# Orders written out for all engines, first transfers two steps wide and feed-forward work by pairs, in a fused ViT tower kernel

**Profile.** One profiled execution on the slowest core, in us unless ns is written; L12 is line 12 of the kernel. 1 busy time (PEld: TensorE's weight loads), 2 busy tenths in 40 slices (PEclk: granted clock), 3 DMA queues, 4 the chain that ended last, 5 costly groups with the idle time before them and its releaser, 6 DMA issues.

```text
span 218.1 us, 3184 instructions; the slowest of 8 cores (210.2 to 218.1 us)
## 1 busy us (share of the span) xinstructions
PE 184.1 (84%) x994; PEld 149.7 (69%) x994; DVE 161.0 (74%) x240; ACT 133.7 (61%) x332; POOL 147.5 (68%) x122
## 2 busy tenths in 40 slices
PE   6379797699889796698988989898989898989974
PEld 6238484687678575587776767777777777778852
DVE  2056996964959959296969796979797786969823
ACT  2108746265654688676768667675757585769830
POOL 2000369873568969396979797979797988967500
PEclk9859999659999999889999999999999999999999
DMA  6999999400000370007301820290047000000012
GB/s 123 242 255 367 299 306 313 188 9 0 3 0 0 90 299 0 0 0 280 131 0 20 333 86 3 51 362 20 5 140 293 0 24 24 5 24 6 25 48 72
DMA packets 7015, 24.24 MB, mean 111 GB/s; under 512 B 852, under 2 KB 3030, under 8 KB 4950
## 3 DMA queue, kind: packets, MB, share of 16 engines
q1 hardware_dynamic: 6848, 23.90, 33.1%
q10 hardware_dynamic: 150, 0.13, 0.4%
HBM read 21.93 MB, written 2.10 MB: 110 GB/s over the span
## 4 chain that ended last, share of the span: by engine, by line
PE 33%; POOL 32%; ACT 12%; issue 12%; DMA 5%; DVE 3%; POOLq 0%; SPq 0%; ACTq 0%; DVEq 0%
POOL ret_prod L345 16%; POOL out_prod L356 11%; PE fold_b L568 8%; PE rec_b L409 5%; DMA xt<-x_cols 5%; PE mix_b L460 4%; PE del L568 3%; PE mix_b L552 3%; POOL key L335 3%; ACT qry L738 2%; POOL rstd L364 2%; ACT state L729 2%; PE del L460 2%; PE fold_b L447 2%; PE del L409 1%
## 5 line engine op out<-in xcount | busy, mean ns | idle before, releaser
L345 POOL TENSOR_TENSOR ret_prod<-state,key 128x1024 f32<-128x1024 f32 x30 | 59.2, 1974 | 27.4 <-ACT state L729 27.3
L356 POOL TENSOR_TENSOR out_prod<-state,qry 128x1024 f32<-128x1024 f32 x32 | 66.8, 2088 | 4.9 <-ACT qry L738 3.9
L974 DVE SCALAR_TENSOR_TENSOR upd<-del,gain_sq,key 128x1024 f32<-128x1024 f32 x32 | 40.9, 1277 | 25.1 <-PE del L409 25.1
L568 PE MATMUL fold_b<-w1g,w2g 128*128 128x257 f32 x224 | 54.4, 386 | 0.0
L568 PEld LDWEIGHTS fold_b<-w1g,w2g 128*128 128x128 f32 x224 | 41.9, 197 | 5.1
L409 PE MATMUL rec_b<-ident,ret_prod 128*128 128x128 f32 x240 | 32.8, 281 | 8.9 <-POOL ret_prod L345 8.2
L409 PEld LDWEIGHTS rec_b<-ident,ret_prod 128*128 128x128 f32 x240 | 27.2, 144 | 17.2 <-POOL ret_prod L345 13.5
L992 DVE TENSOR_REDUCE read_sum<-out_prod 128x128 f32<-128x1024 f32 x32 | 38.6, 1208 | 0.0
L985 DVE TENSOR_TENSOR state<-state,upd 128x1024 f32<-128x1024 f32 x30 | 36.6, 1221 | 1.0
L729 ACT ACTIVATE state<-state 128x1024 f32<-128x1024 f32 x30 | 31.6, 1052 | 0.0
L335 POOL TENSOR_TENSOR key<-key,nrecip 128x256 f32<-128x256 f32 x15 | 11.0, 730 | 23.2 <-DVE nrecip L961 23.2
(11 more groups left out here) (134 smaller groups left out, 260.4 us busy)
## 6 DMA issues: line engine op xcount, KB each, us to landing
w1g<-ffn_w SPq DMA_DIRECT2D x8, 1028.0 KB, 5.1
w2g<-ffn_w SPq DMA_DIRECT2D x8, 1024.0 KB, 7.8
xt<-x_cols SPq DMA_DIRECT2D x4, 512.0 KB, 11.6
x<-x_rows SPq DMA_DIRECT2D x4, 512.0 KB, 11.3
out<-h SPq DMA_DIRECT2D x16, 128.0 KB, 2.1
wk_rows<-w_k SPq DMA_DIRECT2D x1, 256.0 KB, 2.9
wv_rows<-w_v SPq DMA_DIRECT2D x1, 256.0 KB, 10.7
wq_rows<-w_q SPq DMA_DIRECT2D x1, 256.0 KB, 12.8
```

The source lines that it names most:

```text
L345: tt(ret_prod[:, h].rearrange("p (c i) -> p c i", i=BLK), state[:, (n - 1) % 2, h].rearrange("p (c i) -> p c i", i=BLK), key[:, n, h * HKE ...
L356: tt(out_prod[:, h].rearrange("p (n i j) -> p j n i", i=BLK, j=BLK), state[:, n % 2, h].rearrange("p (j n i) -> p j n i", j=BLK, i=BLK), q ...
L568: last = mm(unit_bank(u)[:, 0:DIM + 1], w2g[:, g % RING, o, h * P:(h + 1) * P], w1g[:, g % RING, o, :], start=(o == 0), stop=(o == OT - 1) ...
L974: stt(upd[:].rearrange("p (j c) -> p j c", j=BLK).rearrange("p j (n i) -> p j n i", i=BLK), del_b[h][:, 0:P].rearrange("p (n i) -> p n i", ...
```

**Starting point.**

| what | value |
|---|---|
| median of 3 runs | 218.41 us (217.53 to 226.5) |
| profiled execution: span, slowest core (core 1) | 218.1 us |
| spans of the 8 cores | 210.2 to 218.1 us |
| busy: TensorE, VectorE, ScalarE, GpSimd | 184.1, 161.0, 133.7, 147.5 us |
| granted TensorE clock, core 1 | 0.953 |
| chain that ended last | TensorE 33%, GpSimd 32%, ScalarE 12%, issue 12%, DMA 5%, VectorE 3% |
| DMA | 24.24 MB in 7015 packets |

**Computes.**

```python
# scorer: weighted input
h = tanh(x @ W1 + b1); energy = h @ W2 + b2
h = x * softmax(energy over an axis of length 1)
# recurrence over the 16 steps, on layernorm(h), 32 blocks of 8 x 8 state per lane
k, v, q = projections of layernorm(h)
for t in range(16):
    k_norm = k[t] / (norm(k[t]) + 1e-6)              # per block
    delta  = v[t] - einsum('bnij,bnj->bni', S, k_norm)
    S      = tanh(S + einsum('bni,bnj->bnij', delta, k_norm))
    Sq     = einsum('bnij,bnj->bni', S, q[t])
    out[t] = Sq * silu(Sq)
h = h + out
# grouped two-layer product, one weight pair for every two steps, no non-linearity between
h = h + (layernorm(h) @ W1[g].T + b1[g]) @ W2[g].T + b2[g]
```

**Modification.** The loops over the steps and their turn tables go. Each engine gets a straight list of calls, with its waits written between them. Semaphores that counted both halves are split into one per half. Input transfers are two steps wide at first, with waits of the issuing queue between some of them; the softmax batches change with them. Unit keys, layer-norm powers, normalised inputs, output products and stores go by pairs of steps. The squares of the keys are written in the order in which they are summed. The four large products per step (`retrieve` and `query_product`, two halves each) and the two sums `read_out` stay as they are. The first outer product is written straight into the state.

```diff
-BATCHES = [(0, 4), (4, 8), (8, 16)]
-PARTS = [(0, 1), (1, 2), (2, 4), (4, 8), (8, 10), (10, 12), (12, 14), (14, 16)]
-CHUNK = 4
+CHUNKS = [(0, 2), (2, 4), (4, 8), (8, 12), (12, 16)]
+BATCHES = [(0, 2), (2, 8), (8, 16)]
 KEYS = [(0, 1), (1, 2), (2, 4), (4, 6), (6, 8), (8, 10), (10, 12), (12, 14), (14, 16)]
...
-        outer_done, sum_done, state_new = sem("outer_done"), sem("sum_done"), sem("state_new")
+        outer_done, sum_done, state_new = sem_by_half("outer_done"), sem_by_half("sum_done"), sem_by_half("state_new")
...
+            load_weights("k", w_k)
             load_columns(0)
-            sp.dma_start(rows["v"][:], w_v).then_inc(rows_in["v"], 16)
             load_rows(0)
+            load_weights("v", w_v)
+            sp.wait_ge(rows_in["k"], 16)
+            load_weights("q", w_q)
             load_columns(1)
...
-            def unit_key(s):
-                gp.wait_ge(key_ready, key_groups_for(s))
-                gp.wait_ge(nrecip_ok, reciprocals_for(s))
-                k = key[:, s].rearrange("p (h j n) -> p h j n", h=HALVES, j=BLK)
+            def unit_keys(i):
+                lo, hi = KEYS[i]
+                gp.wait_ge(key_ready, i + 1)
+                gp.wait_ge(nrecip_ok, i + 1)
+                k = key[:, lo:hi].rearrange("p s (h j n) -> p (s h) j n", h=HALVES, j=BLK)
...
-            def layer_norm2(m):
-                gp.wait_ge(ve2_ok, m + 1)
-                tt(rstd2[:, m:m + 1], ve2[:, m:m + 1], mhalf[:], ALU.pow).then_inc(rstd2_ok, 1)
+            def inverse_deviations(p):
+                c = slice(2 * p, 2 * p + 2)
+                gp.wait_ge(ve2_ok, p + 1)
+                tt(rstd2[:, c], ve2[:, c], mhalf[:], ALU.pow).then_inc(rstd2_ok, 1)
...
-            for n in range(STEPS):
-                if has(n - 1):
-                    query_product(n - 1, 1)
...
-                if has(n + 1):
-                    retrieve(n + 1, 0)
...
+            retrieve(9, 0)
+            inverse_deviations(2)
+            retrieve(9, 1)
+            query_product(8, 0)
+            query_product(8, 1)
+            retrieve(10, 0)
+            retrieve(10, 1)
+            query_product(9, 0)
+            query_product(9, 1)
+            retrieve(11, 0)
+            inverse_deviations(3)
+            query_product(10, 0)
+            retrieve(11, 1)
+            unit_keys(7)
+            query_product(10, 1)
...
-            def feed_forward(m):
+            def feed_forward(p):
+                pe.wait_ge(xn2T_ready, p + 1)
+                pe.wait_ge(wc_ready, KT * (p + 1))
+                for i in range(2):
+                    for k in range(KT):
+                        last = mm(mix_b[:, i * DIM:(i + 1) * DIM], xn2T[:, p % 2, i, k * P:(k + 1) * P],
+                                  wc[:, p % WC_RING, k, :], start=(k == 0), stop=(k == KT - 1), skip_group_check=True)
+                last.then_inc(y_ready, 1)
...
+            fold(10, 0, 4)
+            pe.wait_ge(dT_out[1], 11)
+            retrieved(12, 0)
+            fold(10, 4, 6)
+            delta(12, 0)
+            fold(10, 6, 8)
+            pe.wait_ge(xn2T_ready, 4)
+            feed_forward(3)
+            turn_fold(10)
...
+            take_retrieved(12, 0)
+            squash(11, 1)
+            take_query(12)
+            gate(10)
+            take_part(10)
+            deviations2(9)
+            squash(12, 0)
+            take_fold(10)
...
+            outer(12, 0)
+            gated(10)
+            update(12, 0)
+            read_out(11, 0)
+            residual(10)
+            read_out(11, 1)
...
-                fn(key_sq[:, i % SQUARES_RING, 0:(hi - lo) * DIM], key_bank(i), ACT.Square).then_inc(ksq_ready, 1)
+                fn(key_sq[:, i % SQUARES_RING, 0:(hi - lo) * DIM].rearrange("p (a n j) -> p a j n", j=BLK, n=HBLOCKS),
+                   key_bank(i).rearrange("p (a j n) -> p a j n", j=BLK, n=HBLOCKS), ACT.Square).then_inc(ksq_ready, 1)
...
+            def add_outputs(p):
+                dve.wait_ge(y_ready, p + 1)
+                both = h2[:, 2 * p:2 * p + 2].rearrange("p s c -> p (s c)")
+                tt(both, mix_b[:], both, ALU.add).then_inc(y_done, 1)
```

More of the change, by code:

```diff
@@ L264, in _ @@
             load_rows(1)
-            for c in range(2, CHUNKS):
-                load_rows(c)
-                load_columns(c)
+            sp.wait_ge(x_in[0], 16)
+            load_columns(2)
+            load_rows(2)
             sp.dma_start(b2g[:], ffn_b2).then_inc(b2_in, 16)
[L269 to L280, removed]
@@ new lines, in _ @@
+            energies(1)
+            pe.wait_ge(ksq_ready, 4)
+            pe.wait_ge(key_ready, 4)
+            keys(4)
+            pe.wait_ge(qry_taken, 1)
+            query(1)
+            value(1, 0)
+            pe.wait_ge(ksq_ready, 5)
+            pe.wait_ge(key_ready, 5)
+            score(2)
+            retrieved(1, 0)
+            energies(2)
+            pe.wait_ge(e_ready, 2)
+            fold(0, 0, 1)
+            delta(1, 0)
+            value(1, 1)
+            pe.wait_ge(dT_out[0], 1)
@@ new lines, in _ @@
+            retrieved(1, 1)
+            fold(0, 1, 3)
+            pe.wait_ge(e_ready, 3)
+            keys(5)
+            fold(0, 3, 4)
+            value(2, 0)
+            delta(1, 1)
+            pe.wait_ge(qry_taken, 2)
+            query(2)
+            fold(0, 4, 6)
+            value(2, 1)
+            pe.wait_ge(ksq_ready, 6)
+            pe.wait_ge(key_ready, 6)
+            score(3)
+            fold(0, 6, 8)
+            pe.wait_ge(dT_out[1], 1)
+            retrieved(2, 0)
+            delta(2, 0)
@@ new lines, in _ @@
+            pe.wait_ge(dT_out[1], 2)
+            retrieved(3, 0)
+            pe.wait_ge(ksq_ready, 8)
+            pe.wait_ge(key_ready, 8)
+            energies(4)
+            fold(1, 3, 6)
+            delta(3, 0)
+            fold(1, 6, 7)
+            pe.wait_ge(h2_ready, 2)
+            query(3)
+            pe.wait_ge(dT_out[0], 3)
+            retrieved(3, 1)
+            pe.wait_ge(qry_taken, 4)
+            query(4)
+            delta(3, 1)
+            value(4, 0)
+            fold(1, 7, 8)
@@ new lines, in _ @@
+            retrieved(5, 0)
+            fold(3, 4, 5)
+            value(5, 0)
+            delta(5, 0)
+            fold(3, 5, 6)
+            value(5, 1)
+            fold(3, 6, 8)
+            pe.wait_ge(h2_ready, 3)
+            query(5)
+            pe.wait_ge(dT_out[0], 5)
+            retrieved(5, 1)
+            value(6, 0)
+            delta(5, 1)
+            turn_fold(3)
+            pe.wait_ge(qry_taken, 6)
+            query(6)
+            pe.wait_ge(wc_ready, 4)
+            fold(4, 0, 4)
@@ new lines, in _ @@
+            fold(5, 3, 6)
+            delta(7, 0)
+            fold(5, 6, 8)
+            pe.wait_ge(xn2T_ready, 1)
+            feed_forward(0)
+            pe.wait_ge(dT_out[0], 7)
+            retrieved(7, 1)
+            turn_fold(5)
+            value(7, 1)
+            value(8, 0)
+            delta(7, 1)
+            pe.wait_ge(h2_ready, 6)
+            query(7)
+            pe.wait_ge(wc_ready, 6)
+            fold(6, 0, 3)
+            pe.wait_ge(qry_taken, 8)
+            query(8)
+            pe.wait_ge(dT_out[1], 7)
@@ new lines, in _ @@
+            retrieved(8, 0)
+            fold(6, 3, 5)
+            delta(8, 0)
+            fold(6, 5, 8)
+            value(8, 1)
+            pe.wait_ge(dT_out[0], 8)
+            retrieved(8, 1)
+            turn_fold(6)
+            delta(8, 1)
+            value(9, 0)
+            pe.wait_ge(h2_ready, 7)
+            query(9)
+            pe.wait_ge(wc_ready, 7)
+            fold(7, 0, 5)
+            pe.wait_ge(dT_out[1], 8)
+            retrieved(9, 0)
+            pe.wait_ge(y_done, 1)
@@ new lines, in _ @@
+            turn_normals(1)
+            delta(9, 0)
+            fold(7, 5, 8)
+            value(9, 1)
+            pe.wait_ge(dT_out[0], 9)
+            retrieved(9, 1)
+            value(10, 0)
+            turn_fold(7)
+            delta(9, 1)
+            pe.wait_ge(xn2T_ready, 2)
+            feed_forward(1)
+            pe.wait_ge(wc_ready, 8)
+            fold(8, 0, 1)
+            pe.wait_ge(h2_ready, 8)
+            query(10)
+            fold(8, 1, 2)
+            pe.wait_ge(dT_out[1], 9)
@@ new lines, in _ @@
+            retrieved(10, 0)
+            value(10, 1)
+            fold(8, 2, 3)
+            delta(10, 0)
+            pe.wait_ge(y_done, 2)
+            turn_normals(2)
+            pe.wait_ge(dT_out[0], 10)
+            retrieved(10, 1)
+            fold(8, 3, 8)
+            delta(10, 1)
+            pe.wait_ge(xn2T_ready, 3)
+            feed_forward(2)
+            pe.wait_ge(h2_ready, 9)
+            query(11)
+            turn_fold(8)
+            pe.wait_ge(dT_out[1], 10)
+            retrieved(11, 0)
@@ new lines, in _ @@
+            pe.wait_ge(wc_ready, 9)
+            fold(9, 0, 2)
+            value(11, 0)
+            fold(9, 2, 4)
+            delta(11, 0)
+            fold(9, 4, 8)
+            value(11, 1)
```

(118 more changed lines are left out.)

1375 lines of the change are left out of this document (865 added, 510 removed).

**Estimate beforehand.** GpSimd was taken to bound the kernel from first retrieval to last, with TensorE close behind. From 218 us, 13 (loop), 3 (head) and 1 (tail) were subtracted to give 201 us, range 192 to 210.

**Outcome.** Run time went down by 10.8%.

The changed kernel takes 194.26 us (193.8 to 195.57, 4 runs). Before it was 218.41 us in the first three runs, and 222.45 us over four of them. The ratio of the two is 0.8922, with a 95% interval of 0.8841 to 0.9004: 10.8% faster.

A forecast was written before the change was run, and what follows sets the result against it.

The forecast's parts named there:

- GpSimd bounds the loop, with TensorE close behind: From first retrieval to last, GpSimd was said to bound the kernel: 154.4 us for 14 steps, 11.0 us each.
- 14 x 0.9 = 13 us saved in the loop: In the 14 recurrence steps, explicit orders remove idle time, each step falling from 11.0 to 10.1 us.
- The forecast of 10.1 us a step: Expected length of a recurrence step, above GpSimd's floor of about 9.1 us because TensorE is also busy.
- Most of it in the first six steps: Where in the recurrence most of the 13 us saving was expected to fall.
- A smaller first transfer saves 3 us in the head: At the start, halving the 10.77 us transfer should save about 3 us on the path to the first state.
- The tail gives 1 us: After the last retrieval 32 us remain; folds and output products stay the same work, so only 1 us is gained.
- TensorE will itself be almost full: In the recurrence, TensorE, already busy 17.86 of 20 us, was expected to be almost full at 10.1 us a step.
- Orders that fit badly give the gain back, about 216 us: Rival: engines wait for each other every step, returning 1 us per step; chance of within 2% 0.07, over 2% slower 0.04.
- TensorE's 184 us of busy time: Over the whole run, the amount of work below which TensorE was said to be unable to go.
- The floor of 9.1 us a step: GpSimd's least work per recurrence step after the change, with unit keys costing about the same and the power halved.

**Why the prediction was right in its direction and range, and which steps of it missed.**

The prediction was 201 us (192 to 210), 17 us less than before; measured were 194.26 us, and 23.6 us less on the median core. The direction and the range held. The sum was too small, and of its three terms only one had the right cause. That it came within 7 us is in part luck: the head's term was 4 us too large, and the terms of the loop and of the tail were each 5 us too small.

**The main cause.** The gain comes from the written-out order, above all on TensorE. In steps 7 to 15 GpSimd's retrieval products (state times key, `ret_prod`) wait for ScalarE's tanh of the state. That tanh (half 0) starts 0.3 us after its state sum in the changed kernel, where it started 2.6 us after it, and a step takes 9.1 us and not 10.3. The clearest evidence is a kernel that keeps everything of the change but runs each fold unit of 16 products in one go at the place of its first piece, not cut into pieces between the recurrence's products. It took 220.72 us, 1.2% slower than the kernel before the change: the whole gain was gone (steps 1 to 7 in 76.2 us, with 66.5 us in the changed kernel and 75.2 us before; steps 7 to 15 in 84.6 us, with 72.8 and 82.4 us). So the rest of the change (pairs, smaller transfers, a semaphore for each half, the new layout of the squares) gives nothing without the places of the folds. The opposite test keeps the orders and does the pair work of GpSimd, ScalarE and VectorE step by step in place; it took 194.58 us, no different from 194.26 us. Cut folds are thus necessary in this plan. They are not shown to be enough: the kernel before cut each unit already, into pieces of 10 and 6 products at fixed places, and its folds were not tried at other places. The semaphores, the layout of the squares and TensorE's pairs were not undone one by one either.

**"GpSimd bounds the loop, with TensorE close behind."** This was wrong of the kernel before and came true in the changed one. Before, GpSimd was the busiest engine next to TensorE between the retrievals, but idle for over 1.2 us a step. What set the period was a chain through queues that run in their order: side work ahead of the retrieved sum on TensorE, that sum's copy ahead of the tanh on ScalarE, then GpSimd idle. Exchanging the copy and the tanh in the kernel before, with no other edit, cut the steps 7 to 15 from 82.4 to 76.8 us and the run to about 213 us. The chain of waits of that kernel then lay on TensorE's list alone, with 1.4 us of waiting for ScalarE's fold copies in every step.

In the late steps of the changed kernel (7 to 15, core 5) GpSimd waits ahead of its retrieval products for 2.0 of 73 us:

```profile
L329 POOL TENSOR_TENSOR ret_prod<-state,key 128x1024 f32<-128x1024 f32 x17 | 33.4, 1967 | 2.0 <-ACT state L984 1.8
```

There more GpSimd work does cost time. These are the same steps on core 0 (busy us of PE, PEld, DVE, ACT, POOL), first of the changed kernel, then with all pair work done step by step:

```profile
92.20:165.10 72.90, 71.84 (x442) 63.57 (x443) 67.92 (x83) 55.15 (x149) 70.98 (x42) 1.00 0.28 102
91.00:165.00 74.00, 72.45 (x442) 63.20 (x443) 68.13 (x87) 56.85 (x164) 73.12 (x51) 1.00 0.28 101
```

GpSimd works 2.1 us more and the steps take 1.1 us longer; they take as long when only GpSimd's pairs are undone. The run is not longer, because steps 1 to 7 take 1.2 us less, most of it in one wait of GpSimd, ahead of the first retrieval of step 4 (2.3 us in the changed kernel, 1.3 us with the pairs undone). Why this wait is shorter was not traced.

TensorE takes its list as it stands. The Trainium skill's page "TensorE: Matmul & The Clock Gate", section "Step-by-step: what each phase is for", says that matmuls stay in program order and only weight loads are pulled ahead. The traces agree: with whole folds a retrieval sum whose input was ready at 119.06 us started at 121.44 us, after the fold and the projection in front of it.

**"14 x 0.9 = 13 us saved in the loop."** The mechanism named, idle time taken out by orders, was the right one; the term was too small: 8.7 us in steps 1 to 7 and 9.6 us in steps 7 to 15, 18.3 us together. One reason is a misread row. The retrieval at 31.80 us in the chain of waits was half 1's, and the one at 186.2 us half 0's of step 15; the first one of step 1 started at 26.07 us on that core, so a step had cost 11.4 us there (11.3 us on the median core) and not 11.0. With 11.3 us the same forecast gives 16 us. The forecast of 10.1 us a step came near the 9.95 us measured from step 1 to 15. "Most of it in the first six steps" missed: the early and the late steps gave about the same.

**"A smaller first transfer saves 3 us in the head."** This missed: the first retrieval started 1.2 us later, not earlier. On the slowest core of each kernel the first score product starts at 9.35 us and not at 12.10 us, so the transfer did arrive sooner. The 2.75 us were used up on the way to the first state: it was ready at 26.51 us, and at 26.00 us before. The term left out the work that stands between the two. Part of it is order again: the first outer product ended at 24.14 us (24.38 us before), but its tanh started only at 25.47 us (24.99 us before), behind the squares of a later group of keys, 1.11 us, and their copy, 0.64 us, on ScalarE. The head also varies with TensorE's clock. On this core of the changed kernel the granted clock was 0.57 from 9.35 to 12.4 us, right after 1.80 us without a matmul, and 0.50 (1.2 GHz, the lower of its two levels) from there to 14.5 us, and the first key projection took 2.05 us. On core 4 it was 1.00 (2.4 GHz) from 2 to 27 us, the projection took 1.11 us, and the first retrieval started at 22.86 us. This does not explain the loss: on core 0 of the kernel before, at 1.00 until 22 us, that start was at 21.61 us. With the first four steps in one transfer again the median core of the changed kernel took 1.4 us longer, at a head that varies by 4 us between cores.

**"The tail gives 1 us."** It gave 6.1 us (28.0 to 21.9). The stretch was also misread: the last retrieval starts at 190.33 us and not at 186.2 us, so 28 us remained and not 32. The argument, that the folds left to the end are the same work, looked at TensorE's amount only. Leaving 5.2 us of fold products out of the last two units of the kernel before shortened its tail by 1.1 us, so the amount was not what held it. In both kernels VectorE completes the moments of step 15 (an operation that starts 15.5 us after the last retrieval). From there to the end of the last addition the kernel before needs a further 10.1 us, and the changed one 4.3 us (2.2 us follow in both). In the kernel before the normalisation of step 15 waits 3.4 us for a transpose of step 13, and the single-step output products, each waiting for the addition of the last, follow. In a variant of the kernel before with its output products moved, turning the inputs of steps 13 to 15 earlier, together with early key projections, took the tail from 28.6 to 27.2 us. Doing VectorE's joined additions of the changed kernel singly again left its tail at 21.9 us. That TensorE's joined output products account for the rest is read from the traces and was not isolated.

**"TensorE will itself be almost full."** This held: 71.85 of 73 us in the late steps of the changed kernel.

```profile
93.00:166.00 73.00, 71.85 (x443) 63.64 (x444) 68.07 (x83) 55.26 (x150) 71.04 (x43) 1.00 0.27 102
```

The kernel before, over the same steps:

```profile
103.00:186.00 83.00, 74.44 (x437) 60.88 (x436) 69.32 (x84) 57.70 (x152) 72.86 (x49) 1.00 0.29 101
```

Nearly the same work in each of the four engines (busy time down by 1 to 3 us) fits into 10 us less. The Trainium skill's page "Perfetto Trace Analysis", section "Identifying the Most-Contended Engine", says to judge TensorE not by matmul busy time but by its share of peak arithmetic (MFU) and by the busy share of its weight loads. The trace has the second: 63.64 of 73 us against 60.88 of 83, so there too the share rose, from 73% to 87%.

**"Orders that fit badly give the gain back, about 216 us."** The changed kernel did not do this, but the risk was real. In the kernel before with copy and tanh exchanged, moving one output product of 0.87 us to another place of TensorE's list (and its addition on VectorE's) made each late step 0.84 us longer, and the run 2.1% slower than before. The step also took TensorE's 184 us of busy time for a floor; the changed kernel shows 174.6 us for as many instructions (998 and 994 in the traces).

**What to carry to other kernels.**

Where several engines at 75 to 90% run a recurrence, ask of every product on its path what stands ahead of it in its engine's own list when its input arrives, and cut long side work (here a fold of 3.5 us) into pieces that fit the gaps between the recurrence's products. Fewer and larger instructions in the side work gave nothing to the run here; on GpSimd they shortened the late steps, where it is idle for 2.0 of 73 us, by 1.2 us, and so they count once the order no longer leaves gaps. A move by hand in one queue lands in the way of the other half as easily as out of it, so check both halves' waits after each, and for a place that costs time, look for a second chain of equal length before counting its whole price.

**What the runs showed of the hardware.**

Writing the key squares in the order in which they are summed moves cost from VectorE to ScalarE and adds 0.2 us a group. ScalarE's write of 128x512 elements went from 0.60 to 1.12 us, and VectorE's sum of it from 1.02 to 0.68 us. The kernel before:

```profile
L898 DVE TENSOR_REDUCE raw_sumsq<-key_sq 128x64 f32<-128x512 f32 x7 | 7.1, 1022 | 0.0
L711 ACT ACTIVATE key_sq<-mix_b 128x512 f32<-128x512 f32 x6 | 3.6, 599 | 10.0 <-PE mix_b L460 10.0
```

The changed kernel:

```profile
L965 ACT ACTIVATE key_sq<-mix_b 128x512 f32<-128x512 f32 x7 | 7.8, 1115 | 2.2 <-PE mix_b L496 2.2
L1342 DVE TENSOR_REDUCE raw_sumsq<-key_sq 128x64 f32<-128x512 f32 x7 | 4.8, 682 | 3.5 <-ACT key_sq L965 3.4
```

GpSimd's durations overstate what an operation takes from its queue. The trace gives 1.97 and 2.09 us for the two products, but in a full stretch the next operation starts 1.93 and 1.95 us after them, and a power over two columns costs 0.70 us where one over a single column costs 0.55. The floor of 9.1 us a step that was worked out from the durations was thus about 0.4 us too high: with the distances of starts (1.23 us for a key pair, 0.66 us for a power pair) it is 8.7 us.
